# A convolution's front: vectors packed with the weights, GpSimd held back, VectorE alone on the first rows

## The edit

- Variance, gamma, mean and beta are four extra columns ahead of the weights in one tensor, put together on the host; the four small loads are gone.
- VectorE makes the `combine` tiles, GpSimd the identity first. ScalarE does a dummy activation before its first real one.
- Image 0's loads are 3, 2, 2 and 1 chunks in place of 2, 2, 2, 1 and 1. VectorE's order is: the weights' scale with no statistics between, three chunks, both clips, five chunks.
- GpSimd begins its first differences when both clips are done, and its second when the second unit's `rest` is.
- Image 0's units are top, bottom, set 0, set 1.
- VectorE alone scales, copies and subtracts the first unit's rows, without the shift: (x + centre) * scale. It does so for the second unit's `xn` and `rest` too.
- Several one-column products are written with a scalar operand.
- TensorE's 40 idle matmuls become 44 in one place, and the averages go between the weights' forms.

```diff
-    UNITS = [(i, kind) for i in range(B) for kind in (("top", 0, "bottom", 1) if i < B - 1 else ("top", 0, 1, "bottom"))]
+    ORDERS = (("top", "bottom", 0, 1), ("top", 0, "bottom", 1), ("top", 0, "bottom", 1), ("top", 0, 1, "bottom"))
+    UNITS = [(i, kind) for i in range(B) for kind in (ORDERS[i])]
+    FIRST_SET = 2
-    LOADS = (2, 2, 2, 1, 1)
+    LOADS = (3, 2, 2, 1)
+        packed = sb("packed", [P, VECTORS + P * TAPS])
+        par, wraw = packed[:, 0:VECTORS], packed[:, VECTORS:]
...
         def _(gp):
...
-            gp.wait_ge(combine_ok, 3)
-            for dy, form, times in ((0, 0, 2.0), (0, 1, 1.0), (0, 2, 1.0), (1, 1, 1.0), (1, 2, -1.0),
-                                    (2, 1, 1.0), (2, 2, 1.0), (2, 3, -2.0)):
-                gp.tensor_scalar(combine[:, dy, form, :], ident[:, :], times, 0.0, ALU.mult, ALU.add).then_inc(combine_ok, 1)
...
-                image_loaded(gp, i)
+                if u == FIRST_SET:
+                    for landed in x0_in[:2]:
+                        gp.wait_ge(landed, 16)
+                else:
+                    image_loaded(gp, i)
...
-            differences(1)
+            gp.wait_ge(wclip_ok, 2)
+            differences(FIRST_SET)
             group_scale(0)
+            gp.wait_ge(rest_ok, 1)
             differences(3)
             differences(5)
...
         def _(act):
-            for n, (v, landed) in enumerate(((var, scale_in), (gamma, scale_in), (mean, shift_in), (beta, shift_in))):
-                act.dma_start(par[:, n:n + 1], v.rearrange("(c a) -> c a", a=1)).then_inc(landed, 16)
+            act.wait_ge(eps_ok, 1)
+            act.activation(parts_of[:, 0, 0, 0:1], eps[:, :], ACT.Copy)
...
         def _(dve):
...
+            def centred(r0, r1, to):
+
+                return dve.tensor_scalar(to, xt[:, 0, r0 * W:r1 * W], centre[:, 0, :], scale[:, 0, :], ALU.add, ALU.mult)
...
+            for n in range(LOADS[0]):
+                chunk_stats(n)
             clip(0)
-
             clip(1)
+            for n in range(LOADS[0], CHUNKS):
+                chunk_stats(n)
+            dve.wait_ge(bn_ok, CHUNKS)
+            dve.bn_aggr(chan[:, :], stats[:, :, :].rearrange("p b s -> p (b s)")).then_inc(chan_ok, 1)
...
+            first_image_variance()
+
+            dve.wait_ge(border, 4)
+            dve.wait_ge(centre_ok, 2)
+            dve.wait_ge(scale_ok, 1)
+            for n, (r0, r1) in enumerate(EARLY):
+                piece = xn[:, 0, r0 * W:r1 * W]
+                centred(r0, r1, piece).then_inc(early_xn, 1)
+                dve.wait_ge(early_xn, n + 1)
+                dve.tensor_copy(edge_words(head, 0)[:, r0:r1, :], piece.rearrange("p (r w) -> p r w", w=W)).then_inc(early_head, 1)
+                if n == 0:
+                    first_image_shift()
+                dve.wait_ge(early_head, n + 1)
+                dve.tensor_tensor(edge_words(rest, 0)[:, r0:r1, :], piece.rearrange("p (r w) -> p r w", w=W),
+                                  edge_words(head, 0)[:, r0:r1, :], ALU.subtract).then_inc(early_rest, 1)
+
+            lo, hi = input_rows(1)
+            centred(lo, hi, xn[:, 1, :]).then_inc(early_xn, 1)
+            dve.wait_ge(early_xn, 3)
+            dve.wait_ge(head_ok, 1)
+            dve.tensor_tensor(edge_words(rest, 1), xn[:, 1, :].rearrange("p (r w) -> p r w", w=W), edge_words(head, 1),
+                              ALU.subtract).then_inc(rest_ok, 1)
+            pair_sums(FIRST_SET)
...
+            pair_sums(3)
...
         def _(pe):
...
+            pe.wait_ge(ident_ok, 2)
+            pe.wait_ge(ws_ok, 1)
+            warm(44)
             pe.wait_ge(wq_ok, 2)
...
+            pe.wait_ge(combine_ok, 9)
+            form_weights(0)
+            pe.wait_ge(average_ok, 3)
+            pe.wait_ge(chan_ok, 1)
+            group_average(mid[1][:, 0, 0:1], chan[:, 0:1], gmean_done)
+            form_weights(1)
+            pe.wait_ge(spread_ok, 1)
+            group_average(mid[1][:, 1, 0:1], spread[:, :], gvar_done)
+            form_weights(2)
```

More of the change, by code:

```diff
@@ L37, with conv_block @@
 POOL_SETS = (5, 6)
-def conv_block(nc, x, w, gamma, beta, mean, var, out):
+def conv_block(nc, x, weights, out):
     B, C, H, W = x.shape
@@ L54, in conv_block @@
     SETROWS = SROWS + 2 * PAIRS
-    UNITS = [(i, kind) for i in range(B) for kind in (("top", 0, "bottom", 1) if i < B - 1 else ("top", 0, 1, "bottom"))]
+    ORDERS = (("top", "bottom", 0, 1), ("top", 0, "bottom", 1), ("top", 0, "bottom", 1), ("top", 0, 1, "bottom"))
+    UNITS = [(i, kind) for i in range(B) for kind in (ORDERS[i])]
     U = len(UNITS)
+    FIRST_SET = 2
     CHUNKS = 8
     CROWS = H // CHUNKS
-    LOADS = (2, 2, 2, 1, 1)
+    LOADS = (3, 2, 2, 1)
     WHALF = P * TAPS // 2
+    VECTORS = 4
     PARTS = 2
@@ L152, in conv_block @@
         power = sb("power", [P, 1])
-        wraw = sb("wraw", [P, P * TAPS])
+        packed = sb("packed", [P, VECTORS + P * TAPS])
+        par, wraw = packed[:, 0:VECTORS], packed[:, VECTORS:]
         ws = sb("ws", [P, P * TAPS])
@@ L162, in conv_block @@
         combine = sb("combine", [P, 3, FORMS, P], F16)
-        par = sb("par", [P, 4])
         eps = sb("eps", [P, 1])
@@ L188, in conv_block @@
         w_in = [sem(f"w_in{n}") for n in range(2)]
-        scale_in = sem("scale_in")
-        shift_in = sem("shift_in")
         x_out = sem("x_out")
@@ L193, in conv_block @@
         const_ok = sem("const_ok")
+        ident_ok = sem("ident_ok")
         combine_ok = sem("combine_ok")
@@ L246, in conv_block @@
         last_out = sem("last_out")
+        early_xn = sem("early_xn")
         early_head = sem("early_head")
         early_rest = sem("early_rest")
-        EARLY = ((0, EB + 1, (early_head, early_rest)), (EB + 1, EROWS, (head_ok, rest_ok)))
+        EARLY = ((0, EB + 1), (EB + 1, EROWS))
         block = ctx.enter_context(nc.Block())
@@ L297, in subtract_head @@
             e = edge_no(u)
-            eng.wait_ge(xn_ok, e + 1)
-            eng.wait_ge(head_ok, e + 1)
+            eng.wait_ge(xn_ok, e - 1)
+            eng.wait_ge(head_ok, e)
             if e >= 2:
@@ L319, in _ @@
         def _(sp):
-            wv = w.rearrange("o i h w -> o (i h w)")
-            for n in range(2):
-                sp.dma_start(wraw[:, n * WHALF:(n + 1) * WHALF], wv[:, n * WHALF:(n + 1) * WHALF]).then_inc(w_in[n], 16)
+            for n, (lo, hi) in enumerate(((0, VECTORS + WHALF), (VECTORS + WHALF, VECTORS + 2 * WHALF))):
+                sp.dma_start(packed[:, lo:hi], weights[:, lo:hi]).then_inc(w_in[n], 16)
             for n, chunks in enumerate(LOADS):
@@ L347, in _ @@
         def _(gp):
+            gp.memset(ident[:, :], 0.0).then_inc(ident_ok, 1)
+            gp.wait_ge(ident_ok, 1)
+            gp.affine_select(out=ident[:, :], in_=ident[:, :], compare_op=ALU.not_equal, fill=1.0, base=0,
+                             pattern=[[-1, P]], channel_multiplier=1).then_inc(ident_ok, 1)
             gp.memset(power[:, :], -0.5).then_inc(const_ok, 1)
             gp.memset(eps[:, :], GN_EPS * LIFT ** -2 / PARTS).then_inc(eps_ok, 1)
[L350 to L354, removed]
             gp.memset(average[:, :, :], 1.0 / GSIZE).then_inc(average_ok, 1)
@@ L362, in _ @@
                              pattern=[[GSIZE, GROUPS], [0, GSIZE]], channel_multiplier=-1).then_inc(average_ok, 1)
-            gp.wait_ge(prep, 1)
-            gp.wait_ge(const_ok, 1)
-            gp.tensor_tensor(rsq[:, :], vareps[:, :], power[:, :], ALU.pow).then_inc(rsq_ok, 1)
-            gp.wait_ge(combine_ok, 3)
-            for dy, form, times in ((0, 0, 2.0), (0, 1, 1.0), (0, 2, 1.0), (1, 1, 1.0), (1, 2, -1.0),
-                                    (2, 1, 1.0), (2, 2, 1.0), (2, 3, -2.0)):
-                gp.tensor_scalar(combine[:, dy, form, :], ident[:, :], times, 0.0, ALU.mult, ALU.add).then_inc(combine_ok, 1)
             def differences(u):
@@ L396, in add_pooled @@
                                  ALU.add).then_inc(pool_out, 1)
-            differences(1)
+            gp.wait_ge(const_ok, 1)
+            gp.wait_ge(prep, 1)
+            gp.tensor_tensor(rsq[:, :], vareps[:, :], power[:, :], ALU.pow).then_inc(rsq_ok, 1)
+            gp.wait_ge(wclip_ok, 2)
+            differences(FIRST_SET)
             group_scale(0)
+            gp.wait_ge(rest_ok, 1)
             differences(3)
@@ L405, in _ @@
                     group_scale(i)
-                if is_edge(u + 1):
+                if is_edge(u + 1) and u >= 1:
                     subtract_head(gp, u + 1)
@@ L442, in variance @@
                 act.wait_ge(gvar_done, i + 1)
-                act.wait_ge(eps_ok, 1)
                 act.activation(parts_of[:, i, 3, :], mid[1][:, 1, 0:PARTS], ACT.Identity, scale=LIFT ** -2,
@@ L460, in edge_head @@
                     act.wait_ge(edge_done, e - 1)
[L461 to L468, removed]
+                act.activation(edge_words(head, u), image_rows(i)[:, lo:hi, :], ACT.Identity, bias=shift[:, i, :],
```

(126 more changed lines are left out.)

## The computation

```python
# x (32, 128, 56, 56), w (128, 128, 3, 3)
fact = gamma * rsqrt(var + 1e-5)
ws = w * fact[:, None, None, None]
delta = max(abs(ws), axis=(1, 2, 3), keepdims=True) / 127
wq = clip(round(ws / delta), -128, 127) * delta
g = x.reshape(B, 32, 4, H, W)
n = ((g - mean(g)) / sqrt(var(g) + 1e-5)).reshape(x.shape)   # over (2, 3, 4)
y = conv(n, wq, stride 1, padding 1)
d = delta[:, 0, 0, 0]
y = y + round((beta - mean * fact) / d)[None, :, None, None] * d
out = x + where(y >= 0, y, 0.125 * y)
```

## Baseline

| | us |
|---|---|
| median time of 3 runs (range) | 114.03 (113.74 to 114.09) |
| the profiled execution's own time | 114.17 |
| its span on the slowest core, core 5 | 112.6 |
| spans of all cores | 110.5 to 112.6 |
| busy TensorE / VectorE / ScalarE / GpSimd | 90.3 / 79.8 / 76.3 / 57.1 |
| first weights half used by VectorE | 4.30 |
| image 0's first load used by VectorE | 9.24 |
| GpSimd's power for image 0's scale: start, duration | 19.07, 0.55 |
| first matmul of the first unit | 26.25 |

### Profiler output for the unedited kernel

How to read it: one execution, slowest core, us unless ns; L and a number is a source line. 1 busy time by engine, 2 the same in 40 slices (tenths; PEclk the granted TensorE clock), 3 DMA queues, 4 the chain that set the end, 5 groups by cost and what they waited for, 6 DMA issues and landing times.

```text
span 112.6 us, 2084 instructions; the slowest of 8 cores (110.5 to 112.6 us)
## 1 busy us (share of the span) xinstructions
PE 90.3 (80%) x650; PEld 63.8 (57%) x650; DVE 79.8 (71%) x104; ACT 76.3 (68%) x113; POOL 57.1 (51%) x50
## 2 busy tenths in 40 slices
PE   0000955906999999989999999999799999999880
PEld 0000935304665876767488668748575785758460
DVE  2335998999914595499759858975949496990961
ACT  0009524394628999989989999899978959208250
POOL 6535193996297001199397119999201409002900
PEclk9999997695589999999999999999999999999999
DMA  1679999992001100600330052033004200420065
GB/s 38 187 188 313 353 298 337 352 334 94 6 0 62 43 0 0 270 24 0 160 125 0 0 211 80 0 155 133 6 0 180 108 0 6 183 102 0 0 274 194
DMA packets 4618, 13.56 MB, mean 120 GB/s; under 512 B 1024, under 2 KB 1792, under 8 KB 4224
## 3 DMA queue, kind: packets, MB, share of 16 engines
q1 hardware_dynamic: 4032, 13.44, 33.7%
q10 hardware_dynamic: 576, 0.00, 0.3%
HBM read 7.01 MB, written 6.42 MB: 119 GB/s over the span
## 4 chain that ended last, share of the span: by engine, by line
PE 36%; ACT 14%; DVE 13%; POOL 13%; issue 12%; DMA 8%; SPq 1%; ACTq 1%; POOLq 0%; DVEq 0%
PE rows L859 22%; PE mid L890 8%; DMA xt<-in_x 8%; PE rows L903 5%; ACT unused L437 5%; POOL pairs L382 4%; POOL pairs L385 4%; POOL rest L303 4%; ACT xn L479 2%; DVE rest L746 2%; DVE wclip L725 2%; DVE shift L626 2%; ACT phead L505 2%; DVE stats L693 2%; POOL scale L390 1%
## 5 line engine op out<-in xcount | busy, mean ns | idle before, releaser
L859 PE MATMUL rows<-head,wT 128*128 128x280 f16 (+2 forms) x144 | 37.5, 297 | 4.9 <-DVE rest L746 3.5
L859 PE MATMUL rows<-rest,wT 128*128 128x280 f16 (+2 forms) x144 | 37.4, 296 | 0.0
L652 DVE SCALAR_TENSOR_TENSOR prest<-pairs,scale,phead 128x2016 f16<-128x2016 f32 x8 | 21.0, 2621 | 1.0 <-ACT phead L505 0.8
L903 PE MATMUL rows<-phead,wF 128*128 128x280 f16 (+1 forms) x96 | 21.6, 272 | 0.0
L903 PE MATMUL rows<-prest,wF 128*128 128x280 f16 (+1 forms) x96 | 21.6, 272 | 0.0
L382 POOL TENSOR_TENSOR pairs<-xt 128x1008 f32<-128x1008 f32 x8 | 19.3, 2418 | 3.5 <-DMA xt<-in_x 3.5
L303 POOL TENSOR_TENSOR rest<-xn,head 128x616 f16<-128x616 f32 x7 | 10.3, 1471 | 20.8 <-ACT xn L479 17.8
L859 PEld LDWEIGHTS rows<-head,wT 128*128 128x128 f16 x144 | 14.8, 102 | 10.5 <-issue 6.2
L890 PE MATMUL mid<-phead,wF 128*128 128x504 f16 x48 | 18.1, 377 | 0.3 <-issue 0.3
L890 PE MATMUL mid<-prest,wF 128*128 128x504 f16 x48 | 18.1, 377 | 0.0
L859 PEld LDWEIGHTS rows<-rest,wT 128*128 128x128 f16 x144 | 14.6, 102 | 4.2
(11 more groups left out here) (97 smaller groups left out, 128.7 us busy)
## 6 DMA issues: line engine op xcount, KB each, us to landing
xt<-in_x SPq DMA_DIRECT2D x3, 1568.0 KB, 15.3
out<-xt SPq DMA_DIRECT2D x7, 504.0 KB, 3.0
out<-xt SPq DMA_DIRECT2D x7, 280.0 KB, 2.3
xt<-in_x SPq DMA_DIRECT2D x3, 392.0 KB, 8.6
wraw<-in_L_conv_w SPq DMA_DIRECT2D x2, 288.0 KB, 4.0
out<-xt SPq DMA_DIRECT2D x2, 252.0 KB, 3.3
xt<-in_x SPq DMA_DIRECT2D x2, 196.0 KB, 8.0
out<-xt SPq DMA_DIRECT2D x1, 196.0 KB, 2.6
```

The source lines that it names most:

```text
L652: dve.scalar_tensor_tensor(words(prest, u), pairs[:, k % RING, :, :], scale[:, i, :], words(phead, u), ALU.mult, ALU.subtract).then_inc(pr ...
L859: ins = pe.matmul(rows[u % 2][:, b, 0:r1 * W - r0 * W], wT[:, tap, :], part[:, e % 2, r0 + dy:r1 + dy, dx:dx + W], start=(tap == 0 and par ...
L903: ins = pe.matmul(to, wF[:, dx, m, :], part[:, 2 * p0 + odd:2 * p1 + odd - 1:2, dx:dx + W], start=(dx == 0 and n == 0), stop=(dx == 2 and ...
```

## Forecast, written ahead of the run

The prediction took TensorE to bound the kernel from 26.2 us, its end following the first direct convolution's start. From 114.03 us it took 6.4 for the earlier start and added 0.4 for VectorE's longer list: 108.0 us, range 106.6 to 110.2.

## Timing with the edit

The edit saved 2.8% of the run time.

| | before | after |
|---|---|---|
| median time, us | 114.03 | 111.18 |
| ratio to before, 95% interval | 1 | 0.9717, 0.9663 to 0.9771 |
| profiled execution: its own time, span of the slowest core | 114.17, 112.6 (core 5) | 110.66, 109.1 (core 0) |
| spans of all cores | 110.5 to 112.6 | 106.0 to 109.1 |
| power for image 0's scale starts, us | 19.07 | 16.03 |

The change made the kernel 2.8% faster, some 3.2 us.

What follows compares the result with a forecast made beforehand.

Steps and rivals of the forecast that it cites:

- The first direct unit will start at 19.8 us: First direct convolution: first matmul at 19.8 us instead of 26.25, 6.4 us earlier, with GpSimd waiting while VectorE works.
- The chain of scaling, copying and subtracting: VectorE's work on image 0's first 336 columns before the first matmul: about 1.4 us with gaps.
- The statistics will end at about 16.0 us: Image 0's statistics on VectorE: end at about 16.0 us, from 14.13, with two clips of some 0.7 us among them.
- TensorE is never idle after its start: From 26.2 us TensorE is nearly never idle, 16.91 of 17.20 us busy, so the end follows the first direct convolution's start.
- The clock's cost will be unchanged: TensorE's start in the first units: again at 1.2 GHz, as for 5.60 us at 0.50 before; priced as unchanged.
- The strongest way to slower: Both direct units at 1.2 GHz cost 5.6 us, late first-set halves 1.3 us: 114.5 us; chance of slower 0.05.
- VectorE's longer list ahead of image 0's first set: VectorE's work before image 0's first set: its longer list gives back 0.4 us of the gain.

## Looking back

### Why the prediction was right in its direction and wrong in its size

The forecast was 108.0 us (106.6 to 110.2); measured were 111.18.

- *The first direct unit will start at 19.8 us, 6.4 us earlier, since VectorE's operations stretch beside GpSimd's pair differences.* It started at 18.46, 7.79 us earlier, and the reason held where a run tested it. With GpSimd's differences let loose during the first rows, the three operations on 336 columns (scale, copy, subtract) took 2.35, 1.20 and 2.43 us instead of 0.46, 0.34 and 0.51, the start was 23.97 us, and the kernel took 113.5. The Trainium skill, SBUF — State Buffer, "Who interferes with whom", says that VectorE and GpSimd share one port pair as an exclusive lock, so that the later of two conflicting operations blocks. The traces agree: in that run each of the three began 0.1 to 0.3 us after a GpSimd difference and ended 0.2 to 0.4 us after it. Not every operation stretched: the statistics did not. The clips took 0.81 us in place of 3.14 with GpSimd idle beside them. The chain of scaling, copying and subtracting, put at 1.4 us, took 1.51.
- *The statistics will end at about 16.0 us.* They ended at 13.50. I had put the clips at the time when the whole image lands; with the weights' chain free of statistics and of the four small loads, the factor for rounding was ready at 8.35 us in place of 11.71, and both clips were over at 10.64. No run took the packed vectors, the load sizes or the order of VectorE's list back alone, so how the 3.04 us gained ahead of image 0's power divide among them is not shown.
- *TensorE is never idle after its start, so the end follows the start.* This is the step that failed. It was read from the kernel before, where GpSimd had been idle for 7.98 us when image 1's variance came. The change starts the rest of the kernel 7.8 us earlier, but GpSimd's second differences begin at 21.52 us where they had begun at 19.59 before, and VectorE's work on the first sets, which now falls on the same time, stretches a pair of them to 4.33 and 3.27 us (2.31 and 1.25 before, for the same sizes where VectorE had little to do; 2.40 and 1.51 for this same pair where it ran earlier, in the run with GpSimd let loose). GpSimd takes its list in order, and the power of image 1 (the -0.5 power that gives its scale, 0.99 us of work on one column) stands behind all of them. It started 2.75 us after its input was there. TensorE, which cannot begin image 1's first edge without `rest` (the second of the input's two 16-bit parts, made with that scale), stood idle for 3.9 us.
- *The main cause of the measured outcome* is these two together: a start 7.8 us earlier, and a lead partly given back at image 1's first edge, where TensorE waits 3.9 us for `rest` and then runs most of that edge at half speed, 7.34 us in place of 4.50. The lead was 7.79 us at the first matmul, 6.38 at that edge's start, 3.54 at its end and 3.5 at the end of the kernel. With only the differences of image 1's second set moved behind that power and that `rest`, the kernel took 107.4 us, ratio 0.9392 to before against 0.9717: some 3.7 us were lost there. With one more such operation put ahead of the power, the power came 1.2 to 1.7 us later, and a single time was 112.44 us.
- *The clock's cost will be unchanged: TensorE begins at 1.2 GHz as before.* On the slowest core the cost nearly was (2.84 us against some 2.8), but not in its place, and that is luck. All eight cores had a granted clock of 1.00 up to their first matmul. Four kept it through the first units and lost it at image 1's edge; four fell to half speed within 1.4 us of the first matmul, for about 3 us, and two of these fell again at image 1's edge. The strongest way to slower that I named, half speed through both of the first units, didn't happen; its 5.6 us for 48 matmuls at 0.23 in place of 0.12 us are 5.3 by these figures.
- *VectorE's longer list ahead of image 0's first set will cost 0.4 us.* TensorE waited 0.5 us there.

What stays open: why the clock fell in the first unit on four cores and not on the other four, whose list of work was the same, and why at image 1's edge it fell after waits of 2.45 and 2.47 us on two cores and not after 2.43 us on two others.

### What to carry to other kernels

When a stage is pulled forward, follow every engine's queue in order to the next point where the stages meet, not only the engine that bounds: an engine with 8 us of idle time there may have none once the rest moves and its own work is held back. A tiny operation on the path (here one column, 0.55 us) belongs ahead of bulk work that nobody waits for yet. And holding one engine back to spare another is a trade: note when its delayed work will run, and beside what.

### What the runs showed of the hardware that I had not expected

- A product of two one-column tiles, written with two tensor inputs, took 2.13 us on VectorE in the kernel before while GpSimd's 2.32 us difference ran. Written with one of them as a scalar operand it took 0.20 us beside GpSimd's difference of 2.40 us that began 0.15 us ahead of it (in the run without GpSimd's wait). As far as these two show, for one column the form decides. The same form over 336 columns did stretch, to 2.35 us from 0.46, so the form alone is no protection.
- The statistics did not suffer: three of them took 1.51 us with GpSimd's differences running through all of it, about 0.5 us each as without.
- The stretching goes both ways: GpSimd's differences of 504 columns took 3.27 us beside VectorE's operation on 2016 columns, and 1.26 us without.
- At image 1's edge, four cores that had waited 3.9 us ran part of the edge at half speed, 25 of its 36 matmuls on the slowest core. After waits of 2.45 and 2.47 us two cores did so too; after 2.43 us two others, of the same execution, kept full speed. All four of these had already run part of the first unit at half speed.
